# Moving the multiply of swapped pairs from POOL to DVE in the attention layer of a four-layer kernel

## The chip, the cores and the metric

One core of one Trainium2 chip. The metric is device time in microseconds, from launch to end of one execution. Below, PE is TensorE (PEld its weight loads), DVE is VectorE, ACT is ScalarE, POOL is GpSimd, SP is SyncE.

## The reference

Four residual layers over x of shape (8, 512, 128) in float32, each `x = x + attn(layernorm(x)) + ffn(layernorm(x))`. Layer 0 has a routed feed-forward part (top 4 of 64 experts). The change is in layer 1, linear attention with rotary embedding:

```python
q, k = rmsnorm(q, gq), rmsnorm(k, gk)      # over 128 columns
def apply_rope(t, cos, sin):
    tr, ti = t[..., 0::2], t[..., 1::2]
    out_r = tr * cos - ti * sin
    out_i = tr * sin + ti * cos
    return jnp.stack([out_r, out_i], axis=-1).reshape(t.shape)
q, k = relu(apply_rope(q, cos, sin)), relu(apply_rope(k, cos, sin))
vk  = einsum('bhlp,bhld->bhpd', vpad, k)
res = einsum('bhpd,bhld->bhlp', vk, q)
attn = res[..., :-1] / (res[..., -1:] + EPS_LIN)
```

The rotation is computed as `t * C + swap(t) * S`, where `swap` exchanges the two members of each pair of columns and S holds (-sin, sin).

## The kernel before

The program is a chain of stages. At the end of each, all engines meet (a counter that SP waits for, and a go signal that it gives), so time saved inside one stage reaches the end of the program directly. Layer 1 is one such stage, `layer1()`.

Its work goes in 8 batches of 512 tokens (B = 8), each in 4 tiles of 128 tokens (TPB = 4). The order on each engine is written out by hand as a loop `for i in range(-2, B + 1)`. In iteration i the engines do the attention of batch i, the tail of batch i-1 and the layer norm of batch i+1, and DVE gates the rows of batch i+2. An iteration is named here by its i.

What layer 0's experts produced lies in DRAM, sorted by expert, and is fetched back a tile at a time: POOL issues four indirect DMAs (gathers, L1106) for each tile into `xtok`, a ring of 8 tiles (R = 8). DVE multiplies the four rows of each token by their gates and sums them (`gate_rows`, L1618 for the first, L1622 for the three others), then counts `tile` up. POOL may fetch tile t when tile t-8 has been summed. The first 8 tiles are fetched in the stage before; `pool_prog` of layer 1 fetches tiles 8 to 31, which are 96 gathers. Iterations 0 to 5 consume them, four each: two tiles in `gate_rows(i+2, 0)`, two in `gate_rows(i+2, 2)`. Iterations 6 and 7 gate none.

The rotation in iteration i is a chain of steps on tiles of 128 x 1024 float32 (queries and keys of 512 tokens):

- ACT squares (L1492); DVE sums (`mean_squares`, L1645); ACT takes the root (L1518); DVE inverts (L1649) and scales (`norm_qk`, L1653), which gives `normed`.
- DVE centres the next batch (`centre`, L1631), which has nothing to do with the rotation.
- DVE: `part_c = normed * table_c` (`turn_parts`, L1661).
- POOL: `part_s = swapped(normed) * table_s` (`swapped_part`, L1763). The swap is in the read pattern: pairs of columns, innermost step -1.
- DVE: `part_c += part_s` (`rotate`, L1666). ACT's `keys` (L1542) and PE's `turn_queries` (L1420) wait for it, then `keys_times_values` (L1428) on PE and `own_heads` (L1684, L1685) on DVE.

On DVE there follow, in this order: `invert_y` (L1706), `gate_mix` (L1673), `mix_into_x` (L1677), `invert_deviation` (L1635), the first two tiles' gating, `own_heads`, the other two tiles' gating, `normalise` (L1639, which gives `xn` of batch i+1), `project_into_x` (L1713, L1716), `divide` (L1693 to L1699), and in the next iteration `qkv_bias` (L1597), `mixes` (L1603) and `add_rows` (L1627). The product that makes queries, keys and values (`project_qkv`, L1346 on PE) waits for `xn`.

POOL's queue is in order: two tiles of gathers, the multiply of batch 0, four tiles, the multiply of batch 1, and so on. The multiply of batch b stands ahead of the gathers for tile 8+4b+2:

```python
for t in range(R, TILES):
    if t % TPB == 2:
        swapped_part((t - R - 2) // TPB)
```

The tables `table_c` and `table_s` are made once at the stage's start by pairs of 128 x 128 multiplies on DVE: L1585 reads the gain in plain order, L1586 reads it with pairs swapped, by the same kind of pattern as the multiply of the change.

Of the kernel before, what the change touches and what calls it, by code (L numbers as in the profile page):

```python
# [20 lines left out]
ALU = mybir.AluOpType  # L21
# [3 lines left out]
B, T, D = 8, 512, 128  # L25
# [3 lines left out]
TPB = T // P  # L29
# [54 lines left out]
def program(nc, A, cst_dram, at, out, upto=99, dbg=None):  # L84
    ctx = ExitStack()
    with ctx:
# [10 lines left out]
        def sem(name):  # L97
            if name in lasting:
                return lasting[name]
            names = names_of_stage.setdefault(current[0], [])  # L100
            if name not in names:
                names.append(name)
            return of_stage[names.index(name)]
# [1000 lines left out]
        def fetch_rows(pool, t):  # L1104
            for k in range(K0):
                pool.indirect_dma_start(out=got0[:, t % RING0, k, :], out_offset=None, in_=Ys0[t // TH],  # L1106
                                        in_offset=bass.IndirectOffsetOnAxis(ap=place0[k][:, t:t + 1], axis=0)).then_inc(sem(f"got0_{t % RING0}"), 16)
# [198 lines left out]
        def layer1():  # L1306
            s = lambda n: sem(f"l1_{n}")
            off = [0]

            def take(n):  # L1310
                off[0] += n
                assert off[0] <= 16384
                return arena[:, off[0] - n:off[0]]
            QW = 3 * D + 1
            R = 2 * TPB
# [4 lines left out]
            table_s = take(TPB * 2 * D).rearrange("p (t c) -> p t c", t=TPB)  # L1320
            normed = take(TPB * 2 * D).rearrange("p (t c) -> p t c", t=TPB)
            part_c = take(TPB * 2 * D).rearrange("p (t c) -> p t c", t=TPB)
            part_s = take(TPB * 2 * D).rearrange("p (t c) -> p t c", t=TPB)
# [252 lines left out]
            def dve_prog(dve):  # L1576
# [79 lines left out]
                def turn_parts(b):  # L1656
                    dve.wait_ge(s("normed"), b + 1)
                    if b:
                        dve.wait_ge(s("kf"), b)
                        dve.wait_ge(s("q_turned"), b)  # L1660
                    dve.tensor_tensor(part_c, normed, table_c, ALU.mult).then_inc(s("part_c"), 1)  # L1661

                def rotate(b):
                    dve.wait_ge(s("part_c"), b + 1)
                    dve.wait_ge(s("part_s"), b + 1)
                    dve.tensor_tensor(part_c, part_c, part_s, ALU.add).then_inc(s("rotated"), 1)  # L1666
# [51 lines left out]
                for i in range(-2, B + 1):  # L1718
# [12 lines left out]
                    if now:  # L1731
                        turn_parts(i)
                        rotate(i)
# [18 lines left out]
                        divide(i)  # L1752

            def pool_prog(pool):
                def swapped_part(b):

                    if b == 0:
                        pool.wait_ge(s("prep"), 1 + 4 * TPB + 2)
                    pool.wait_ge(s("normed"), b + 1)
                    if b:  # L1760
                        pool.wait_ge(s("rotated"), b)
                    swapped = normed.rearrange("p t (w two) -> p (t w) two", two=2)[:, :, ::-1]
                    pool.tensor_tensor(part_s.rearrange("p t (w two) -> p (t w) two", two=2), swapped,  # L1763
                                       table_s.rearrange("p t (w two) -> p (t w) two", two=2), ALU.mult).then_inc(s("part_s"), 1)

                for t in range(R, TILES):
                    if t % TPB == 2:
                        swapped_part((t - R - 2) // TPB)
                    if t == TH:
                        pool.wait_ge(sem("rows_stored"), 2)  # L1770
                    pool.wait_ge(s("tile"), t - R + 1)
                    fetch_rows(pool, t)
                for b in range(B - 2, B):
                    swapped_part(b)

            stage(pe_prog, act_prog, dve_prog, pool_prog)

        layer1()
# [792 lines left out]
```

## Time and profile before

| what | value |
|---|---|
| median of 3 runs | 1304.87 us (1304.81 to 1307.8) |
| profiled execution, its own time | 1303.16 us |
| its span, first to last instruction | 1301.4 us |
| its mean granted TensorE clock | 0.843 |
| layer 1 in it | about 445 to 690 us |

Busy shares are averages over stages with different limits. A row of the timeline gives start and length in us of one instruction or of several alike in succession (xN), and in brackets the idle time of the engine before it with what ended it. DVE starts an instruction a little before the one ahead of it has ended, so the time that an instruction takes from its engine is the distance from its start to the next start.

### The profile page before, as it was taken

The page shows a single profiled execution, that of the slowest core. Times are in us where ns is not written, and L with a number is a line of the kernel's source. Part 1 is how long each engine was busy: PE and PEld are TensorE (multiplying, and loading weights), DVE is VectorE, ACT ScalarE, POOL GpSimd, SP SyncE. Part 2 cuts the span into 40 slices and gives each one's busy share as a digit, 9 for nine tenths or more (in the row PEclk, how much of TensorE's full clock was granted, in tenths as well). Part 3 has the DMA queues.
Part 4 walks back from the last instruction along what each step waited for, and adds up shares of the span by engine and source line. Part 5 has one row for each costly group of instructions (what it writes and reads, how often), then busy time and mean ns, then how long its engine had stood idle before and what let it go on. Part 6 is the DMA issues. An engine that isn't in the chain of part 4 may idle for free.

```text
span 1301.4 us, 19652 instructions
## 1 busy us (share of the span) xinstructions
PE 988.0 (76%) x5464; PEld 714.6 (55%) x5466; DVE 794.6 (61%) x2174; ACT 429.2 (33%) x879; POOL 460.0 (35%) x491
## 2 busy tenths in 40 slices
PE   6646886877777566676669478899768799998886
PEld 4532332767667434354446145699644588886443
DVE  3685334555455566776763523577646688886888
ACT  4221222444445233334433223333212223322322
POOL 2077777000440146665410071111270365661000
PEclk9557998899899866767777778899867799998999
DMA  9978511555575311111006061011110000000000
GB/s 295 283 181 243 186 50 57 167 161 162 159 200 166 95 25 38 39 39 35 17 1 194 1 206 54 23 56 53 40 49 9 1 1 2 1 1 1 25 17 25
DMA packets 166656, 109.19 MB, mean 84 GB/s; under 512 B 13153, under 2 KB 154817, under 8 KB 166578
## 3 DMA queue, kind: packets, MB, share of 16 engines
q1 hardware_dynamic: 155042, 85.64, 23.0%
q0 software_dynamic: 10592, 21.48, 5.8%
q10 hardware_dynamic: 944, 1.14, 0.3%
q8 instruction: 36, 0.59, 0.2%
q14 instruction: 42, 0.34, 0.1%
HBM read 56.71 MB, written 51.51 MB: 83 GB/s over the span
## 4 chain that ended last, share of the span: by engine, by line
PE 43%; DVE 15%; issue 9%; POOL 7%; DMA 5%; ACT 4%; POOLq 0%; ACTq 0%; SPq 0%; DVEq 0%
PE psum L1217 8%; PE psum L1228 7%; PE psum L2141 5%; POOL xtok L1106 4%; PE psum L2161 4%; DVE arena L2462 4%; PE psum L1207 2%; PE psum L2369 2%; DMA arena<-kernel_pad 2%; PE psum L2129 2%; POOL work L234 1%; PE psum L1231 1%; ACT work L1251 1%; DMA work<-Xs 1%; POOL arena L1763 1%
## 5 line engine op out<-in xcount | busy, mean ns | idle before, releaser
L1106 POOL DMA_INDIRECT xtok<-Ys,place x128 | 128.3, 1002 | 220.1 <-SPq L1190 107.9
L901 POOL DMA_INDIRECT Xs<-xtok,place x128 | 122.9, 960 | 98.1 <-DVE place L868 59.4
L1163 DVE COPY xn<-arena 128x128 f32 x384 | 71.4, 230 | 100.6 <-issue 93.3
L1217 PE MATMUL psum<-work,xn 128*128 128x128 f32 x512 | 74.8, 291 | 41.2 <-ACT work L1251 24.7
L1217 PEld LDWEIGHTS psum<-work,xn 128*128 128x128 f32 x512 | 64.5, 198 | 53.9 <-issue 31.1
L1257 ACT ACTIVATE work<-psum 128x512 f32<-128x512 f32 (+1 forms) x104 | 49.3, 474 | 133.8 <-PE psum L1228 92.2
L2369 PE MATMUL psum<-work,xn 128*128 128x512 f32 x128 | 66.8, 657 | 16.4 <-DVEq L2466 16.4
L2462 DVE SCALAR_TENSOR_TENSOR arena<-psum,arena 128x128 f32<-128x128 f32 x256 | 69.1, 343 | 4.1 <-DVE arena L2462 3.8
L2115 POOL TENSOR_TENSOR arena<-arena 128x640 f32<-128x640 f32 x32 | 40.5, 1284 | 83.7 <-ACT arena L2198 83.7
L1228 PE MATMUL psum<-xn,work 128*128 128x128 f32 x512 | 68.4, 278 | 0.0
L1346 PE MATMUL psum<-turnedT,xn 128*128 128x384 f32 x64 | 37.0, 724 | 40.9 <-DVE xn L1639 40.9
L1207 PE MATMUL psum<-cst,work 128*128 128x128 f32 x296 | 54.7, 294 | 15.8 <-DMA work<-Xs 15.6
L2120 POOL TENSOR_TENSOR arena<-arena 128x896 f32<-128x896 f32 x32 | 60.0, 1898 | 18.2 <-PE psum L2161 12.4
L2141 PE MATMUL psum<-cst,arena 128*128 128x128 f32 x512 | 62.5, 284 | 3.7 <-DVE arena L2115 3.7
L1228 PEld LDWEIGHTS psum<-xn,work 128*128 128x128 f32 x512 | 63.2, 194 | 0.2
L2141 PEld LDWEIGHTS psum<-cst,arena 128*128 128x128 f32 x512 | 60.1, 147 | 4.9 <-DVE arena L2115 4.9
L2161 PE MATMUL psum<-cst,arena 128*128 128x128 f32 x512 | 58.7, 273 | 0.4 <-DVE arena L2120 0.4
L1251 ACT ACTIVATE work<-psum 128x512 f32<-128x512 f32 (+1 forms) x104 | 49.0, 471 | 28.6 <-PE psum L1207 28.3
L2161 PEld LDWEIGHTS psum<-cst,arena 128*128 128x128 f32 x512 | 56.3, 140 | 0.7 <-DVE arena L2120 0.6
L1163 POOL COPY xtok<-arena 128x128 f32 x40 | 13.8, 344 | 116.7 <-PE psum L1231 74.5
L2369 PEld LDWEIGHTS psum<-work,xn 128*128 128x128 f32 x128 | 24.4, 206 | 53.0 <-DVEq L2466 32.9
L2115 DVE TENSOR_TENSOR arena<-arena,psum 128x1408 f32<-128x1408 f32 x32 | 50.3, 1613 | 2.9 <-ACT arena L2198 2.9
(404 smaller groups left out, 2262.8 us busy)
## 6 DMA issues: line engine op xcount, KB each, us to landing
Xs<-arena SPq DMA_DIRECT2D x32, 512.0 KB, 6.7
work<-Xs SPq DMA_DIRECT2D x64, 256.0 KB, 3.1
Ys<-work SPq DMA_DIRECT2D x64, 256.0 KB, 2.2
arena<-kernel_pad SPq DMA_DIRECT2D x8, 1024.0 KB, 6.7
Xs<-xtok,place POOLq DMA_INDIRECT x160, 2.2
Xs<-arena SPq DMA_DIRECT2D x10, 256.0 KB, 4.5
work<-Xs SPq DMA_DIRECT2D x40, 64.0 KB, 1.8
Ys<-work SPq DMA_DIRECT2D x40, 64.0 KB, 1.5
```

The source lines that it names most:

```text
L901: pool.indirect_dma_start(out=Xs0[h], out_offset=bass.IndirectOffsetOnAxis(ap=place0[k][:, t:t + 1], axis=0), in_=xtok[:, t, :], in_offset ...
L1106: pool.indirect_dma_start(out=got0[:, t % RING0, k, :], out_offset=None, in_=Ys0[t // TH], in_offset=bass.IndirectOffsetOnAxis(ap=place0[k ...
L1163: last = copy(now[:, r % 4, a:b, :].rearrange("p f d -> p (f d)"), weights[:, bass.ds(e * (FB * D) + (a - j * FB) * D, (b - a) * D)])
L1207: last = pe.transpose(PS[r % 2][:, j * P:(j + 1) * P], rows_in[:, r % 4, j, :], ident)
L1217: last = pe.matmul(PS[2 + r % 2][:, q * P:(q + 1) * P], up_now[:, r % 4, q, :], rowsT[:, r % 2, q // FB, :], start=True, stop=True)
L1228: last = pe.matmul(dst, hidden[:, r % 2, j * FB + f, :], down_now[:, r % 4, j * FB + f, :], start=(f == 0), stop=(f == FB - 1 and down_bia ...
L1251: act.activation(rowsT[:, r % 2, 0:G, :], PS[r % 2][:, 0:W].rearrange("p (s d) -> p s d", s=G), ACT.Copy).then_inc(s("rowsT"), 1)
L2115: return eng.tensor_tensor(qk[:, n % 2].rearrange("p (d h g) -> p d h g", d=HD, h=H)[:, :, h0:h1], q_of(n)[:, :, h0:h1].unsqueeze(3).broad ...
L2141: last = pe.matmul(ST[:, (2 * j + i) * P:(2 * j + i + 1) * P], qk[:, n % 2, (2 * d + i) * P:(2 * d + i + 1) * P], ident, is_transpose=True ...
L2161: last = pe.matmul(OT[b % 2][:, t * P:(t + 1) * P], pv[:, n % 2, g].rearrange("p h d -> p (h d)"), ident, is_transpose=True, start=(g == 0 ...
L2369: pe.matmul(PS[4 + n % 4][:], cols(xn, b)[:, t * P:(t + 1) * P], experts[:, 4 * D * i:4 * D * (i + 1)], start=True, stop=True).then_inc(s( ...
L2462: dve.scalar_tensor_tensor(acc[:, n, :], PS[4 + m % 4][:, (e % 4) * D:(e % 4 + 1) * D], gate[:, b % 2, t * E3 + e:t * E3 + e + 1], acc[:, ...
```

## The change

In `turn_parts`, DVE now does the multiply of swapped pairs right behind `part_c`. POOL's multiply and its waits go; POOL's queue in this stage holds only gathers. The buffers, the shapes and the access patterns are the same, and so is the semaphore `part_s` for which `rotate` waits.

```diff
 def turn_parts(b):
                     dve.tensor_tensor(part_c, normed, table_c, ALU.mult).then_inc(s("part_c"), 1)
+                    if b:
+                        dve.wait_ge(s("rotated"), b)
+                    swapped = normed.rearrange("p t (w two) -> p (t w) two", two=2)[:, :, ::-1]
+                    dve.tensor_tensor(part_s.rearrange("p t (w two) -> p (t w) two", two=2), swapped,
+                                      table_s.rearrange("p t (w two) -> p (t w) two", two=2), ALU.mult).then_inc(s("part_s"), 1)
...
             def pool_prog(pool):
-                def swapped_part(b):
-
-                    if b == 0:
-                        pool.wait_ge(s("prep"), 1 + 4 * TPB + 2)
-                    pool.wait_ge(s("normed"), b + 1)
-                    if b:
-                        pool.wait_ge(s("rotated"), b)
-                    swapped = normed.rearrange("p t (w two) -> p (t w) two", two=2)[:, :, ::-1]
-                    pool.tensor_tensor(part_s.rearrange("p t (w two) -> p (t w) two", two=2), swapped,
-                                       table_s.rearrange("p t (w two) -> p (t w) two", two=2), ALU.mult).then_inc(s("part_s"), 1)
-
                 for t in range(R, TILES):
-                    if t % TPB == 2:
-                        swapped_part((t - R - 2) // TPB)
                     if t == TH:
                         pool.wait_ge(sem("rows_stored"), 2)
                     pool.wait_ge(s("tile"), t - R + 1)
                     fetch_rows(pool, t)
-                for b in range(B - 2, B):
-                    swapped_part(b)
```

## Rows read from the trace of the kernel before

**Rows 1.** The waits of layer 1, window 460 to 690: waiter, releaser, total, times, longest.

```profile
POOL arena L1763 <- DVE arena L1653: 75.7, 8, 18.4
...
DVE work L1618 <- DMA xtok<-Ys,place: 30.4, 12, 4.8
```

**Rows 2.** The chain that ended last, iteration 2: start, us, what.

```profile
533.09 2.35 POOL arena L1763
535.59 1.79 POOL xtok L1106
...
545.29 2.48 DMA xtok<-Ys,place
...
549.58 0.69 DVE xn L1639
```

**Rows 3.** The timeline of iteration 2, all engines.

```profile
531.79 1.22 DVE L1653 TENSOR_TENSOR arena<-arena 128x1024 f32<-128x1024 f32 x1
532.93 0.68 DVE L1631 TENSOR_TENSOR xn<-xT,psum 128x512 f32<-128x512 f32 x1
533.09 2.35 POOL L1763 TENSOR_TENSOR arena<-arena 128x1024 f32<-128x1024 f32 x1 [5.28 <-DVE arena L1653]
533.53 3.00 DVE L1661 TENSOR_TENSOR arena<-arena 128x1024 f32<-128x1024 f32 x1
...
536.56 1.23 DVE L1666 TENSOR_TENSOR arena<-arena 128x1024 f32<-128x1024 f32 x1
...
541.55 0.95 POOL L1106 DMA_INDIRECT xtok<-Ys,place  x1 [0.30 <-issue]
...
542.80 0.94 POOL L1106 DMA_INDIRECT xtok<-Ys,place  x1 [0.30 <-issue]
542.86 0.29 DVE L1618 TENSOR_SCALAR work<-xtok,gates 128x128 f32<-128x128 f32 x1 [0.37 <-DMA xtok<-Ys,place]
...
547.80 0.29 DVE L1618 TENSOR_SCALAR work<-xtok,gates 128x128 f32<-128x128 f32 x1 [4.65 <-DMA xtok<-Ys,place]
...
560.94 1.23 DVE L1653 TENSOR_TENSOR arena<-arena 128x1024 f32<-128x1024 f32 x1
```

**Rows 4.** The timeline at the stage's start.

```profile
451.25 0.94 POOL L1106 DMA_INDIRECT xtok<-Ys,place  x1 [74.72 <-DVE work L1622]
...
474.48 1.23 DVE L1653 TENSOR_TENSOR arena<-arena 128x1024 f32<-128x1024 f32 x1
...
475.85 2.35 POOL L1763 TENSOR_TENSOR arena<-arena 128x1024 f32<-128x1024 f32 x1 [14.27 <-DVE arena L1653]
```

**Rows 5.** The timeline, iterations 6 and 7.

```profile
647.23 1.22 DVE L1653 TENSOR_TENSOR arena<-arena 128x1024 f32<-128x1024 f32 x1
...
656.16 0.29 DVE L1684 TENSOR_TENSOR arena<-psum,cst 128x128 f32<-128x128 f32 x1 [0.48 <-PE psum L1428]
...
657.01 0.69 DVE L1639 TENSOR_TENSOR xn<-xn,psum 128x512 f32<-128x512 f32 x1 [0.47 <-PE psum L1412]
...
667.96 1.23 DVE L1653 TENSOR_TENSOR arena<-arena 128x1024 f32<-128x1024 f32 x1
...
669.22 1.22 DVE L1661 TENSOR_TENSOR arena<-arena 128x1024 f32<-128x1024 f32 x1
669.26 3.38 POOL L1763 TENSOR_TENSOR arena<-arena 128x1024 f32<-128x1024 f32 x1 [18.37 <-DVE arena L1653]
...
672.74 1.23 DVE L1666 TENSOR_TENSOR arena<-arena 128x1024 f32<-128x1024 f32 x1 [2.30 <-POOL arena L1763]
```

**Rows 6.** Groups by line on DVE, the making of the tables: busy, mean ns, idle.

```profile
L1586 DVE TENSOR_TENSOR arena<-row_L_attn_gk,cst 128x128 f32<-128x128 f32 x4 | 1.2, 290 | 0.0
L1585 DVE TENSOR_TENSOR arena<-row_L_attn_gk,cst 128x128 f32<-128x128 f32 x4 | 1.2, 288 | 0.0
```

**Rows 7.** By stretches, iterations 2 and 6: PE, PEld, DVE, ACT, POOL busy, granted clock.

```profile
533.00:562.20 29.20, 18.60 (x70) 12.50 (x70) 20.79 (x45) 10.83 (x18) 18.47 (x17) 0.71 0.14 36
...
648.40:669.20 20.80, 14.93 (x64) 10.69 (x64) 16.17 (x27) 10.85 (x19) 2.35 (x1) 0.82 0.00 1
```

## The prediction, made before the changed kernel was run

> **What bounds the kernel now.** I read four views of layer 1: the waits, the chain that ended last, the timeline of one iteration, and busy time by stretches. The waits come first because they name the candidate [rows 1]. POOL's multiply waited 75.7 us in total for DVE's scaled queries and keys (L1653), 8 times. DVE's gating waited 30.4 us for gathers to land, 12 times, at most 4.8 us. Only the second is time on a busy engine; the first is an idle POOL, which costs something only if it makes the second. The chain shows that it does [rows 2]: multiply on POOL, then gathers on POOL, the landing of one of them, then `normalise` on DVE. In those 16.5 us (533.09 to 549.58) DVE is not what sets the pace, though it is busy for part of them.
>
> The timeline shows why [rows 3]. POOL stood idle for 5.28 us with its gathers not yet issued, because the multiply of the batch is ahead of them in its queue and waits for L1653. The gathers behind it belong to tiles that DVE gates in the same iteration. One gather starts 1.25 us after the one before (541.55 to 542.80), so a tile takes 5.0 us. DVE asks for the third tile after four gathers (a wait of 0.37) and for the fourth after eight (a wait of 4.65). It isn't the ring that holds POOL: the slot of that tile had been emptied two iterations before, and when the multiply was released, the gathers went at once. The stretches agree [rows 7]: in iteration 2, DVE was busy 20.79 of 29.20 us and POOL 18.47, neither full, since they wait for each other in turn. In iteration 6, which gates nothing, the same loop takes 20.80 us.
>
> **The change, first part: POOL's queue without the multiply.** POOL's first gather of the stage starts at 451.25 [rows 4]. At 461.58 it had finished two tiles and then idled 14.27 us until 475.85. Without the multiply it goes on with tiles 10 and 11 at once, since tiles 2 and 3 were gated long before. From 461.6 it needs 5.0 us a tile: tile 10 is issued by 467 and lands about 2.5 us after its last issue [rows 2], so by about 469; tile 11 by 474. In iteration 2 DVE asked for its third tile 11.07 us after starting L1653 (531.79 to 542.86, less nothing but the 0.37 of waiting) [rows 3]; the same offset in iteration 0 is 474.48 + 10.7 = 485. So the lead is 11 to 16 us at the start. After that POOL needs 16 x 1.25 = 20.0 us for an iteration's four tiles and DVE, as worked out below, 23.1, so the lead grows by 3 us an iteration until the ring of 8 tiles stops POOL, at two iterations ahead. All twelve waits end: -30.4 us [rows 1]. The gathers are the same 96 with the same bytes, only earlier, and SP's queue isn't touched.
>
> What could be late next in their place? Behind the waits on DVE lie `normalise`, `project_into_x` and `divide`. Their inputs come from PE. Iteration 6 is the test, for it has no gathers to wait for: there DVE waited 0.48 us for the product of keys and values and 0.47 us for the spread inverse (L1639) [rows 5]. In iterations 0 to 5 the gating of two tiles, about 2.07 us (0.29 before the wait and 547.80 to 549.58 behind it [rows 2, 3]), stands ahead of each of these places, so it covers both. If that cover were gone they would cost 0.95 an iteration. I take nothing for them.
>
> **Second part: the multiply on DVE.** What the rotation takes now is the stretch from the start of L1661 to that of `rotate`: 533.53 to 536.56, 3.03 us [rows 3]. DVE's own multiply is in it with 3.00, where the same shape took 1.22 in iteration 7 [rows 5]. There DVE started first (669.22) and POOL, at 669.26, took 3.38 in place of 2.35. So the two don't run side by side: whichever starts second is held until the other is done. Now for the new order. An operation of this shape takes 1.14 us from DVE (531.79 to 532.93). The reversed read in pairs is not in the trace at this size. From below, it costs nothing: the tables are made with and without the swap at 290 and 288 ns [rows 6]. From above, I take POOL's own 2.35 for it. The rows on the same engine with the same kind of pattern are the nearer, so I take 1.22. The sum from start of part_c to start of rotate: 1.14 + 1.22 + 0.03 = 2.39, against 3.03. That is 0.64 less in each of iterations 0 to 6 (4.5), and in iteration 7, where it was 3.52 (669.22 to 672.74), 1.13 less. Together -5.6 us. The new wait on `rotated` of the batch before is long met, as `rotate` is DVE's own earlier work; nothing queues behind it. ACT's `keys` and PE's `turn_queries` wait for `rotate` and come earlier by as much.
>
> The Trainium skill (SBUF — State Buffer, Who interferes with whom) says that a DVE operation with two SBUF inputs and a GpSimd operation that reads SBUF exclude each other. The rows of iterations 2 and 7 agree; whoever expected true overlap would instead have charged DVE with the full 1.14 x 8 = 9.1 us more and come to 1283.6 in place of the sum below.
>
> **The sum.** -30.4 - 5.6 = -36.0 us. The span goes from 1301.4 to 1265.4; with the 1.8 us around it, the profiled execution's 1303.16 becomes 1267.2. The median of the runs is 1.7 above that execution, so 1304.87 - 36.0 = 1268.9. An iteration that gates then takes: (560.94 - 474.48) / 3 = 28.8 now, less 30.4 / 6 = 5.1, less 0.6: 23.1 us. Against POOL's 20.0 that leaves DVE, with its round trips to ACT and PE, as what sets the pace.
>
> **The rivals.**
>
> A. *Waits that the gathers hid come up.* The loop's real length is then that of iteration 6, 20.73 us (647.23 to 667.96 [rows 5]), with the gating on top and covering nothing: 20.73 + 2 x 2.07 - 0.64 = 24.2, a gain of 4.6 for each of six, 27.4, and 0.64 + 1.13 for the last two: 29.2, hence 1275.7. For it: the distances through ACT and PE don't shrink. Against it: the two waits above stand right where the gating is.
>
> B. *The reversed multiply takes 2.35 us on DVE.* It costs 8 x 1.13 = 9.0 more: 1277.9. Against it [rows 6].
>
> C. *The gathers starve beside DVE, the other side of the forecast.* The first gather behind the multiply takes 1.79 in place of 0.94 while DVE is in two multiplies [rows 2, 3]; DVE now has four such in a row. If every gather took 1.79 + 0.30 = 2.09, POOL would need 33.4 us an iteration and be the bound. From 451.25, 96 of them end at 651.9 and the last lands at 654.4. Now the last tile is gated from about 634.1 (L1653 of iteration 6 at 647.23, less the 13.14 between 547.80 and 560.94). So the stage would end 20.3 later, less the 1.8 saved in iterations 6 and 7: about 1323.4. Slower by 0.3% begins at 1.94 us a gather ((634.1 + 1.8 + 3.9 - 2.5 - 451.25) / 96), against 1.25 now. If only four an iteration take 1.79, POOL needs 20.0 + 3.4 = 23.4, and the lead of 11 us at the start outlasts that. The Trainium skill (SBUF — State Buffer, the DVE blocks DMA trap) warns of just this for DVE copies in a two-port mode, and says that tensor_tensor has none; by that exception the gathers would not be starved here.
>
> D. *The gathers come no earlier*, held by the ring or by their rows. Then only the 5.6 is gained: 1299.3. Against it: POOL idle ahead of L1763 in every iteration.
>
> TensorE's clock can add to the forecast. The granted clock is 0.71 in iteration 2 and 0.82 in iteration 6, in which PE is idle for less [rows 7]. DVE's waits for PE are below 1 us an iteration, so at most 0.7 x 6 = 4 us: 1264.7.
>
> **Chances and range.** Forecast 0.71, A 0.15, B 0.07, C 0.03, D 0.04. The forecast with the clock's bound below and the 0.95 x 6 of uncovered waits above holds 1264.7 to 1274.6; A and B reach to 1277.9. I give 1264 to 1279. A measurement of this kernel can tell about 0.3% (3.9 us) from no change. All cases but C are faster than that, D barely; some of D falls within it. So faster 0.95, the same 0.02, slower 0.03.
>
> **What would show it.** In the profile after: DVE's waits at L1618 for the gathers gone; 16 operations of the multiply's form on DVE between L1653 and L1666, each at 1.22, none at 3.0; iterations 0 to 5 at 23 us; POOL idle only because of the ring, its gathers one to two iterations ahead. The forecast is wrong if waits for PE or ACT in those iterations sum to more than 1 us above those of iteration 2, if the second multiply is longer than the first, or if POOL has no idle time left.

## The result, and the profile after

The changed kernel took 1267.66 us in the median of 4 runs, against 1306.26 for the kernel before in runs beside it: the ratio is 0.9721, with a 95% interval of 0.9657 to 0.9785. That is 38.6 us less. The forecast was 1268.9, 36.0 less. Single executions of the changed kernel lay between 1265.02 and 1279.12, so the rest of this document reads layer 1 in profiles, where a second profile of the same kernel differs by 0.2 us (before) and 1.2 us (changed), and uses whole times only for their sign and rough size.

Line numbers behind the change shift: `part_c` is still L1661, the multiply of swapped pairs is L1665, `rotate` L1671, `own_heads` L1689, `project_into_x` L1718; the others named here stay. First the waits of the changed kernel in layer 1, window 440 to 660, which answer to [rows 1]:

```profile
...
DVE arena L1649 <- ACT arena L1518: 9.3, 8, 1.3
DVE arena L1635 <- ACT arena L1536: 9.2, 8, 2.9
...
DVE arena L1645 <- ACT arena L1492: 4.7, 8, 1.1
...
DVE arena L1597 <- PE psum L1346: 2.7, 3, 1.7
```

DVE's line for the gathers, 30.4 us, is gone, and so is POOL's wait for L1653. What DVE still waits for is ACT's roots and squares: 9.3, 9.2 and 4.7 us, where the same view of the kernel before had 9.3, 9.2 and 4.9. The timeline of iteration 2 answers to [rows 3]:

```profile
524.91 1.23 DVE L1653 TENSOR_TENSOR arena<-arena 128x1024 f32<-128x1024 f32 x1
525.58 1.37 POOL L1106 DMA_INDIRECT xtok<-Ys,place  x1 [0.30 <-issue]
...
526.65 1.22 DVE L1661 TENSOR_TENSOR arena<-arena 128x1024 f32<-128x1024 f32 x1
...
527.26 1.43 POOL L1106 DMA_INDIRECT xtok<-Ys,place  x1 [0.30 <-issue]
...
527.79 1.22 DVE L1665 TENSOR_TENSOR arena<-arena 128x1024 f32<-128x1024 f32 x1
...
528.99 0.94 POOL L1106 DMA_INDIRECT xtok<-Ys,place  x1 [0.30 <-issue]
529.11 1.23 DVE L1671 TENSOR_TENSOR arena<-arena 128x1024 f32<-128x1024 f32 x1
...
534.96 0.47 DVE L1618 TENSOR_SCALAR work<-xtok,gates 128x128 f32<-128x128 f32 x2
...
547.60 1.23 DVE L1653 TENSOR_TENSOR arena<-arena 128x1024 f32<-128x1024 f32 x1
```

On DVE the scaling (L1653), the two multiplies and the sum take 1.22 or 1.23 us each, the reversed multiply too. Only the centring of the next batch (L1631, 0.68 us) stands between L1653 and L1661. The rotation takes 2.46 us (526.65 to 529.11). At 534.96 DVE starts the first products of the third and the fourth tile one right behind the other, without a wait. The iteration is 22.69 us long. POOL's gathers run through from the stage's start without a pause but their own 0.30, up to the last one at 584.49. So one of the prediction's signs of being wrong has come up, "if POOL has no idle time left", and the ring never stopped it; the part on the lead below says what that meant. The stretches answer to [rows 7]; here are iterations 1 to 3:

```profile
502.40:525.00 22.60, 18.41 (x70) 12.46 (x70) 19.63 (x45) 10.70 (x18) 17.41 (x18) 0.77 0.20 50
525.00:547.70 22.70, 16.36 (x71) 11.23 (x70) 19.73 (x45) 10.80 (x18) 17.52 (x18) 0.85 0.19 49
547.70:570.40 22.70, 17.08 (x71) 11.57 (x70) 19.73 (x45) 10.80 (x18) 17.52 (x18) 0.85 0.20 50
```

DVE is busy for 19.7 of 22.7 us, in place of 20.8 of 29.2; the granted clock is 0.77 to 0.85 in place of 0.71.

Layer 1 as a whole, from the first table product on DVE (L1585) to the first mean of the next stage (L263), took 690.62 - 445.7 = 244.9 us before and 656.73 - 451.7 = 205.0 us now: -39.9. The span fell by 38.2 (1301.4 to 1263.2). The stages ahead of layer 1 were 6.0 us longer in this execution and those behind 4.3 shorter. The change touches none of them.

### The profile page after: what moved, and what is told of

It is laid out like the page before. It is cut to its first block, busy times and chain, and to the rows that moved or that the text cites. A ratio compares the mean times of both kernels' runs of the same rounds, so it can differ in the third digit from the quotient of the medians.

```text
span 1263.2 us, 19646 instructions
## 1 busy us (share of the span) xinstructions
PE 972.8 (77%) x5466; PEld 703.7 (56%) x5466; DVE 787.4 (62%) x2182; ACT 429.0 (34%) x879; POOL 444.3 (35%) x483
## 3 DMA queue, kind: packets, MB, share of 16 engines
q0 software_dynamic: 10592, 21.48, 5.9%
## 4 chain that ended last, share of the span: by engine, by line
PE 43%; DVE 20%; issue 9%; ACT 5%; DMA 4%; POOL 1%; ACTq 0%; DVEq 0%; SPq 0%; POOLq 0%
PE psum L1217 9%; PE psum L1228 7%; DVE arena L2452 5%; PE psum L2131 5%; PE psum L2151 4%; PE psum L1207 2%; DMA arena<-kernel_pad 2%; DVE work L1622 2%; PE psum L2119 2%; ACT work L1251 1%; PE psum L1231 1%; POOL work L234 1%; DVE arena L1597 1%; PE psum L263 1%; DVE work L1603 1%
## 5 line engine op out<-in xcount | busy, mean ns | idle before, releaser
L1207 PEld LDWEIGHTS psum<-cst,work 128*128 128x128 f32 x296 | 37.6, 148 | 21.4 <-DMA work<-Xs 16.8
```

The source lines that it names most:

```text
L1207: last = pe.transpose(PS[r % 2][:, j * P:(j + 1) * P], rows_in[:, r % 4, j, :], ident)
```

## The experiments

All layer lengths are measured as above, in the profiled execution of each kernel. Where one number stands for an iteration that gates, it is that of iterations 1 to 5, which agree within 0.02 us; iteration 0 is up to 1.2 us shorter (21.50 in the changed kernel, 22.44 in its second profile), and why is told with TensorE's clock.

| kernel | layer 1, us | an iteration that gates, us | median, us | ratio to before, 95% interval |
|---|---|---|---|---|
| before | 244.9 | 28.8 (mean of 6) | 1306 to 1308 | |
| before, second profile | 245.1 | 28.8 (mean of 6) | 1298.55, one run | |
| changed | 205.0 | 22.69 | 1267.66 | 0.9721 (0.9657 to 0.9785) |
| changed_again | 206.2 | 22.69 | 1267.28 | 0.9700 (0.9662 to 0.9737) |
| e1_later_on_pool | 215.1 | 24.03 | 1277.42 | 0.9786 (0.9744 to 0.9828) |
| e2_wait_kept | 224.1 | 25.7 (mean of 6) | 1288.24 | 0.9883 (0.9839 to 0.9927) |
| e3_twice | 214.8 | 23.81 | 1275.09 | 0.9783 (0.9731 to 0.9835) |
| e4_no_multiply | 193.2 | 21.48 | 1251.56 | 0.9596 (0.9560 to 0.9632) |
| e5_pe_busy | 246.3 | 27.3 to 29.8 | 1311.78 | 1.0027 (0.9999 to 1.0056) |
| e6_root_first | 197.7 | 21.77 | 1259.49 | 0.9650 (0.9618 to 0.9682) |
| e7_both_roots | 191.2 | 19.9 to 21.7 | 1259.56 | 0.9641 (0.9605 to 0.9676) |
| e8_pe_busier | 244.4 | 28.1 to 30.2 | 1298.19, one run (the kernel before beside it: 1301.28) | |

**e1_later_on_pool: the place in the queue alone.** The kernel before, with the multiply moved on POOL:

```diff
-                    if t % TPB == 2:
-                        swapped_part((t - R - 2) // TPB)
+                    if t % TPB == 0 and t > R:
+                        swapped_part((t - R - TPB) // TPB)
...
-                for b in range(B - 2, B):
+                for b in range(B - 3, B):
```

> The multiply stays on POOL, but its place in POOL's queue is one batch later: behind all four tiles of gathers that DVE gates in the same iteration. My theory (what cost time was the gathers' place behind the multiply) expects DVE's waits for gathers to vanish, as in the changed kernel. What remains is the lock: part_c takes 3.0 us on DVE, so each iteration is about 0.57 us longer than in the changed kernel (23.3 us), and the last 1.1 longer: 5 us in all. POOL needs 20.0 for gathers, about 1 for their stretching and 2.5 for the multiply, 23.5 an iteration, so it comes close to being the bound. Time 1272 to 1277, 30 to 34 us below the kernel before. The rival that the multiply itself on POOL is what costs expects no gain above 5 us: 1300 or more.

The median was 1277.42, 30.6 below the kernel before beside it and just above the 1272 to 1277 expected. DVE has no wait for gathers left. So most of the gain is had without moving the multiply off POOL. What remains between this and the change is 10 us rather than 5. The iteration is 24.03, 1.34 more than in the changed kernel, and the timeline shows where:

```profile
527.53 1.23 DVE L1653 TENSOR_TENSOR arena<-arena 128x1024 f32<-128x1024 f32 x1
...
529.27 3.77 DVE L1661 TENSOR_TENSOR arena<-arena 128x1024 f32<-128x1024 f32 x1
533.08 1.23 DVE L1666 TENSOR_TENSOR arena<-arena 128x1024 f32<-128x1024 f32 x1
```

```profile
528.21 1.37 POOL L1106 DMA_INDIRECT xtok<-Ys,place  x1 [0.30 <-issue]
529.60 2.35 POOL L1763 TENSOR_TENSOR arena<-arena 128x1024 f32<-128x1024 f32 x1
532.11 1.79 POOL L1106 DMA_INDIRECT xtok<-Ys,place  x1 [0.16 <-issue]
```

POOL is in a gather when `normed` is ready (528.76) and starts the multiply at 529.60, 0.84 late; DVE's `part_c` starts at 529.27, ends 1.09 us after POOL's multiply (533.04 against 531.95) and takes 3.77, so nearly all of its work came after POOL's. By the start times DVE was first here, and still it was the one held. The prediction's rule that whichever starts second is held fits iterations 2 and 7 of the kernel before, but not this one; what decides it is not shown. The rotation is 3.81 us against 2.46, which is the 1.35. POOL has no idle time in these iterations, so it is full at 24.03 with 16 gathers and the multiply. The expectation named that danger at 23.5 but did not price the gather in progress.

**e2_wait_kept: the multiply moved, the wait left.** The changed kernel, with one wait put back into POOL's loop:

```diff
                 for t in range(R, TILES):
+                    if t % TPB == 2:
+                        pool.wait_ge(s("normed"), (t - R - 2) // TPB + 1)
```

> The changed kernel, with the multiply on DVE, but POOL still waits for the scaled queries and keys (normed) at the place in its queue where the multiply stood. My theory: the gathers come earlier only by the multiply's own 2.35 us, so DVE's wait for the fourth tile falls by about 2.4 us an iteration and no more; the rotation is 0.57 shorter but that is swallowed by the wait. Six iterations of about 26.4 us, 1288 to 1292 in all. The rival that POOL's time in the multiply is what counts, not its wait, expects the time of the changed kernel, 1268.

It took 1288.24, and layer 1 224.1 us: 20.8 less than before and 19.1 more than the change. The waits of DVE and POOL for each other:

```profile
DVE work L1618 <- DMA xtok<-Ys,place: 15.7, 6, 2.8
```

```profile
POOL xtok L1106 <- DVE arena L1653: 42.6, 6, 14.3
```

The wait for the fourth tile is 2.6 on average in place of 4.6, and the small one for the third has gone. So half of the 30.4 us was the multiply's own time ahead of the gathers, and half the idling before it. An iteration takes 25.7 us, not the 26.4 expected: in iteration 2 the fourth tile is gated 12.87 us after the start of L1653 (525.93 to 538.80), against 16.01 before [rows 3], 3.1 less and not 2.4. The expectation had left out that the multiply's time also stretched the gathers behind it (the first took 1.79). One wait instruction on POOL, with no work attached, costs 19 us here.

**e3_twice and e4_no_multiply: what DVE's time is worth after the change.** In e3 the product is made twice, in e4 not at all:

```diff
+                    if b:
+                        dve.wait_ge(s("spare"), b)
+                    dve.tensor_tensor(spare.rearrange("p t (w two) -> p (t w) two", two=2), swapped,
+                                      table_s.rearrange("p t (w two) -> p (t w) two", two=2), ALU.mult).then_inc(s("spare"), 1)
```

```diff
-                    dve.tensor_tensor(part_s.rearrange(...), swapped, ..., ALU.mult).then_inc(s("part_s"), 1)
...
-                    dve.tensor_tensor(part_c, part_c, part_s, ALU.add).then_inc(s("rotated"), 1)
+                    dve.tensor_tensor(part_c, part_c, table_s, ALU.add).then_inc(s("rotated"), 1)
```

> The changed kernel with the multiply of swapped pairs made twice on DVE (the first time into a tile of its own that nothing reads). If DVE with its round trips sets the pace, each costs its full 1.14 us: 8 x 1.14 = 9.1 us, 1276 to 1278, and no waits for gathers. If gathers starve beside such multiplies (rival C), waits for gathers appear and it costs more than 15. If there is slack on DVE that something else fills, it costs less than 4.

> The changed kernel without the multiply of swapped pairs anywhere: it is left out, and rotate adds the table of sines in its place. This is the price of the multiply on DVE by its absence. If DVE's chain sets the pace and nothing lies behind it, each of the 8 costs 1.14 us plus the 0.1 that rotate waits: layer 1 takes 195 to 196 us in place of 205, iterations of 21.5. If waits for PE or ACT lie right behind (rival A), less than half of that comes out: 200 us or more. If POOL with its 20.0 us of gathers and some 1.4 of stretching holds DVE at 21.5 us, waits for gathers would appear in the later iterations.

One more multiply made the iteration 1.12 longer (23.81), one less made it 1.21 shorter (21.48). Layer 1 went from 205.0 to 214.8 and to 193.2. The 193.2 is 2 us below the expected 195 to 196; that part lies behind the last L1653, where DVE waits 2.3 us less for PE and for ACT's last root, and is not the price of the multiply. Neither kernel had a wait for gathers; in both, DVE's waits for ACT were 9.3, 9.2 and 4.9 us, as in the changed kernel (4.7, and 4.9 in its second profile). This settles rival A for this kernel: no hidden wait stands right behind DVE's chain, in either direction. It settles C too: in e3 four operations with two SBUF inputs stand in a row, with L1653 just ahead of them, one gather takes as long as 1.97 us, and POOL still keeps ahead. In e4 both DVE and POOL take 21.48 us an iteration, and the gathers stay 8.4 us ahead of DVE from tile 15 to tile 31.

**e5_pe_busy, before_again and e8_pe_busier: TensorE's clock.** Layer 1 gained 3.9 us more than forecast. The forecast had named the clock as a possible addition of at most 4. In e5, products that nothing reads fill part of PE's idle time ahead of `xn`; e8 has 20 of them and none in iteration 6.

```diff
                     if now:
                         attend(i)
+                        for _ in range(14):
+                            pe.matmul(PS[3][:, 256:384], ident, ident, start=True, stop=True)
```

> The kernel before, with 14 products of the identity with itself on PE in each iteration, put into columns that nothing reads, in the stretch in which PE waits for xn. Nothing else is changed. If TensorE's clock is what gave the changed kernel the 4 us beyond the forecast, the granted clock in iterations 0 to 5 rises from 0.70 to 0.8 or more, the first products of the next iteration take about 1.5 us in place of 2.9 for four, and the stage is 2 to 4 us shorter. If the 4 us come from elsewhere, the stage is unchanged within 0.5 us.

> The kernel before once more, for a second profile of its layer 1. If the clock of TensorE at the second pair of products for queries, keys and values (L1346) is what makes some iterations longer, the iterations with a fast second pair (about 1.5 us for the four records) take 28.4 to 28.6 us and those with a slow one 29.1 to 29.4, as in the first profile; the layer takes 244 to 246 us.

> As e5_pe_busy, with 20 products in place of 14, and only in iterations 0 to 5, so that nothing is in the way in iteration 6. If the clock is what gave the changed kernel the rest beyond the forecast, every gating iteration with a fast second pair takes 28.5 us, iteration 6 20.7 or less, and the layer 241 to 244 us. If the clock stays low in spite of the products in some iterations, these take 29.2 or more. If long iterations come with a fast second pair too, the clock is not the cause.

As wholes, e5 failed its expectation: the clock rose (0.76 to 0.88 in iterations 0 to 5) but layer 1 was 1.4 us longer. Iteration 6, where PE has no such idle stretch, took 22.34 in place of 20.73, so there the extra products were in the way. e8 took 244.4, 0.5 to 0.7 us less than the kernel before, and missed its 241 to 244. As wholes, then, neither run shows that the clock gives 4 us. By iterations the picture is clear. For each, the length and the time from first to last of the second group of four products of L1346 (tiles 2 and 3), in us:

| iteration | 1 | 2 | 3 | 4 | 5 |
|---|---|---|---|---|---|
| before | 28.59, 1.46 | 29.15, 2.30 | 28.54, 1.46 | 29.32, 2.46 | 28.43, 1.49 |
| before_again | 28.46, 1.46 | 29.22, 2.36 | 28.50, 1.46 | 29.40, 2.49 | 28.47, 1.48 |
| e5 | 28.45, 1.53 | 28.51, 1.53 | 28.50, 1.53 | 29.53, 2.62 | 29.82, 2.77 |
| e8 | 28.52, 1.53 | 28.45, 1.53 | 30.17, 2.77 | 28.53, 1.53 | 28.60, 1.46 |
| changed | 22.69, 1.46 | 22.69, 1.53 | 22.69, 1.53 | 22.69, 1.46 | 22.69, 1.53 |

An iteration is short whenever the second group runs at the full clock and 0.6 to 1.7 us longer whenever it doesn't. The kernel before repeats its own pattern from profile to profile. The added products turned iteration 2 (e5, e8) and iteration 4 (e8) from long to short, and iteration 3 (e8) and iteration 5 (e5) from short to long. Here is the slow case, iteration 4 of e5, on PE and then on DVE:

```profile
609.53 2.93 PE L1346 MATMUL psum<-turnedT,xn 128*128 128x384 f32 x4 [3.27 <-DVE xn L1641]
...
613.40 2.62 PE L1346 MATMUL psum<-turnedT,xn 128*128 128x384 f32 x4
```

```profile
614.92 0.56 DVE L1599 TENSOR_TENSOR arena<-psum,row_L_attn_bqkv 128x384 f32<-128x384 f32 x1 [0.24 <-PE psum L1346]
616.06 0.56 DVE L1599 TENSOR_TENSOR arena<-psum,row_L_attn_bqkv 128x384 f32<-128x384 f32 x1 [0.57 <-PE psum L1346]
```

At 1.2 GHz the four take twice as long (2.93 us, against 1.46 at 2.4 GHz), and DVE's bias (L1599 here) waits for the third and the fourth. From iteration 1 on the first group may be slow without cost: in the changed kernel it took 2.93 in iteration 1, which was 22.69 like the others; by the order of the rows, because `project_into_x` and `divide` stand ahead of the bias on DVE.

Iteration 0, which is not in the table, has no tail of a batch before it, so `project_into_x` is missing there, and a slow first group does cost. The same changed kernel took 21.50 us with a first group of 1.99, and 22.44 with one of 2.93 (changed_again), where DVE's bias waited 0.88 us for it. Before, iteration 0 took 28.73 with groups of 2.93 and 2.01; in e5 it took 27.33 with 1.56 and 1.53, and the waits for gathers were the same 5.1 us.

**e6_root_first and e7_both_roots: what DVE waits for next.** With DVE and its round trips as the bound, ACT's roots are next. Both edits are orders of steps on ACT, in the changed kernel; e6 has the first, e7 both:

```diff
                     if now:
-                        key(i)
                         qk_deviation(i)
+                        key(i)
...
-                    if now:
-                        keys(i)
                     if after:
                         ln_deviation(i + 1)
                     if now:
+                        keys(i)
                         queries(i)
```

> The changed kernel once more, unchanged, as the measure for the other runs of this call and for how far single executions lie apart. 1265 to 1270 in the median; layer 1 (from its first table product to the first mean of the next stage) 205 us, iterations that gate 22.7 us.

> The changed kernel with one pair of steps on ACT in the other order: the root of the mean squares of queries and keys (L1518) ahead of the key's relu and square. DVE waits 1.27 us for that root in each iteration with nothing else to do. My theory that DVE with its round trips sets the pace expects 0.6 to 1.0 us less in each of 8 iterations, layer 1 at 197 to 200 us. If something else than DVE (PE's chain through key and value) is the bound, the wait moves to gate_mix and nothing is gained.

> As the run before, and on ACT also the root of the layer norm's variance (L1536) ahead of the relu of the keys, for which ACT stands idle anyway. DVE's wait of 0.89 us at L1635 goes in each iteration, if nothing else takes its place: 22.7 - 0.8 - 0.9 = 21.0 us an iteration, layer 1 at 190 to 194 us, time 1252 to 1257. At 21.0 us DVE is faster than POOL with its gathers and their stretching (21.46 us for 16 in the changed kernel); the lead of one tile or more at the start should last for six iterations, so no waits for gathers, or short ones at the end.

In e6, DVE's wait at L1649 fell from 9.3 to 2.9 us and layer 1 from 205.0 or 206.2 to 197.7, as expected: 0.9 us in each of iterations 1 to 5, and 2.3 us behind the last L1653. The median is 7.8 below that of changed_again, though single executions of the two overlap (1257.14 to 1265.53 against 1262.11 to 1273.63). In e7 DVE's waits in layer 1 are these (the lines are one lower):

```profile
...
DVE arena L1648 <- ACT arena L1518: 2.9, 8, 0.4
DVE arena L1634 <- ACT arena L1536: 2.9, 1, 2.9
DVE arena L1688 <- PE psum L1428: 2.8, 5, 0.8
```

The wait for the layer norm's root is gone from seven of its eight places, and the one for the product of keys and values has grown from 2.2 us in e6 to 2.8, in five places in place of two. Layer 1 takes 191.2, 6.5 less than in e6 and within the 190 to 194 expected. The medians don't show it: 1259.56 against 1259.49, above the 1252 to 1257 expected, with e7's executions spread from 1250.27 to 1262.42. The order is better by the profile of the layer; for the whole program that is open.

## Why the prediction was right

**The wait on the gathers.** Priced at 30.4 us, all of it. All of it went. e1 shows that it was the place of the multiply ahead of the gathers, and e2 splits it: the wait, put back alone, brings half of the 30.4 back, so the other half was the multiply's time.

**The lead.** It held, though one term in it was wrong. POOL's four tiles were costed at 16 x 1.25 = 20.0 us. In the changed kernel 17 gathers take 22.69 us (525.58 to 548.27), 21.4 for 16, since some last 1.35 to 1.43 beside DVE's long operations. The lead therefore grew by 1.3 us an iteration and not by 3: from the last issue of a tile to its gating it was 13.4 us for tile 11 and 18.7 for tile 31. The ring never stopped POOL, against what the prediction said. That would not have come even by its own numbers, since 11 to 16 us and 3 more in each of six iterations stay under two iterations, 46 us. So the sign "if POOL has no idle time left" was badly chosen: POOL had none until its last gather, and DVE still never waited. The gathers had 11 to 16 us of lead at the start, as forecast, so the error cost nothing.

**The multiply on DVE.** The rotation was forecast at 2.39 and is 2.46; the term between the second multiply and `rotate` is 0.10, not 0.03. Its reversed read costs nothing at 128 x 1024 either: 1.219 us for L1665 and 1.219 for L1661, means over 8. Rival B falls. What pays for it is `part_c`, which took 3.00 beside POOL's multiply [rows 3] and takes 1.22 now. The Trainium skill (SBUF — State Buffer, Who interferes with whom) says that a DVE operation with two SBUF inputs and a GpSimd operation that reads SBUF contend; the trace agrees by these two numbers. e1 shows the same with a longer hold, 3.77, though there the one that started first was held.

**The sum.** Layer 1 gave 39.9, not 36.0: 30.4 from the waits, 5.1 from the rotation (5.6 forecast), and 4.4 that the sum did not have. By iterations, this last part lies in iterations 0, 2, 4 and 6 (1.5, 0.9, 1.0 and 0.5 us); the others have 0.2 each, and the stage's start takes 0.3 back. For iteration 2, for example: 29.15 - 5.02 - 0.57 = 23.56 against 22.69. Iterations 2 and 4 are the ones whose second group of products was slow before. The mis-sized term is the clock's: taken at 0 with a bound of 4, it was near its bound; that it came near in sum is partly luck, since the bound was 0.7 us for each of six iterations, and 3.4 us came in three. It isn't a fixed gain either: in changed_again iteration 0 gave only 0.6 and layer 1 38.7 in all. That the clock accounts for iterations 2 and 4 is shown by the table above, and for iteration 0 by the pairs of runs below it. For iteration 6 it was only read from the trace: its four products of L1388 take 0.60 us from first to last where they took 1.06, and DVE's waits for PE (L1639 and `project_into_x`) are 0.4 us shorter.

**Rival A** fell (e3, e4). The two waits of iteration 6 stayed where they were (0.48, and 0.20 in place of 0.47) and did not appear in the gating ones, which is the cover the prediction had named. **Rival C** was right in its mechanism and far off its price: single gathers do slow down beside DVE, by 0.4 to 0.5 us each and about 1.4 an iteration, where 0.69 for every one of 16 would have been needed. Its last sentence says that by the exception for `tensor_tensor` the gathers would not be starved. They were not starved, but they were slowed: 1.37 and 1.43 us in place of 0.94 beside the `tensor_tensor` operations L1653 and L1661, so here the measurement decides against that exception. The 1.79 us from which the rival was priced is the same thing: that gather started in `part_c` and ended 0.85 us behind it (537.38 against 536.53), and not, as the rival has it, for being beside two multiplies. **Rival D** fell with the waits.

## What to carry to other kernels

Before moving work off an engine, look at what stands behind it in that engine's queue. Here the multiply stood ahead of the gathers in POOL's queue, and that cost 30 us: half by its wait for DVE, half by its own time (e2). e1 got back three quarters of the gain by reordering the queue alone; what it left, 10 us, is mostly the time for which POOL's multiply held DVE. Moved to DVE the same multiply costs 1.2 us an iteration (e4), but `part_c` gives back 1.8, because DVE no longer stands while POOL multiplies. With the transfers ahead, DVE with its round trips was the bound in this kernel, and each of its microseconds counted in full, both ways (e3, e4). The next gain was then the order of small steps on ACT, for which it waits (e6).

## What the runs showed of the hardware

- A gather on POOL that starts while DVE is in a long operation with two SBUF inputs is slowed: 0.94 us otherwise, 1.37 in L1653, 1.43 in L1661, 1.35 in L1603. In each of these cases it ended about 0.8 us after the operation that DVE was in at its start (526.95 against 526.14 for the first). What counts is that start: the gather at 528.99, 0.12 us ahead of `rotate` of the same shape, kept its 0.94, and one that started 0.07 us into a multiply took 1.97 (e3, 527.54 against 527.47). DVE's multiplies beside gathers kept their 1.22.
- A multiply on POOL that comes up while POOL is in a gather lengthened DVE's operation by more than its own 2.35 us: `part_c` took 3.77 us in e1, against 3.00 before and 1.22 alone, though it had started 0.33 us ahead of POOL's.
- Extra products on PE did not hold the clock reliably: with 20 of them in every gating iteration, iteration 3 of e8 still had its second group at 2.77 us, and the layer gained 0.7 us at most.
